# State space layer on one core: the product with C made for one channel tile at a time instead of for two

## The chip, the cores and the metric

One Trainium2 chip, one core of it. The metric is the device time of one execution in microseconds (us). TensorE is PE in the profile (PEld is its weight load), VectorE is DVE, ScalarE is ACT, GpSimd is POOL, SyncE is SP. "ACTq" and "SPq" are the DMA issues of those engines.

## What is computed

A Mamba-like block beside a gated feed-forward block, both added to the input. Batch 2, 1024 positions, width 512, inner width D = 1024, N = 16 states a channel, feed-forward width 1792:

```python
xn = layernorm(x)
u, gate = split(xn @ W_in.T)                  # 2 x 1024 channels
u = silu(conv4(u) + conv_b)                   # causal, 4 taps, by channel
dt, B, C = split(u @ Wx.T, [32, 48])          # 32, 16, 16, each rms-normed
delta = softplus(dt @ Wdt.T + dt_bias)
for t in range(L):
    state = exp(delta_t * A) * state + (delta_t * u_t) * B_t
    y_t = sum_n(state * C_t)
y = (y + u * D_param) * silu(gate)
out = x + y @ W_out.T + (silu(xn @ W_gate.T) * (xn @ W_up.T)) @ W_down.T
```

## The kernel before

Positions lie along the free dimension and channels on the 128 partitions. The 2048 positions are four chunks of T = 512 (an even chunk begins a sequence, an odd one goes on from the state kept by the chunk before it). The 1024 channels are eight tiles of 128, taken in pairs (Q = 2): so 4 x 4 = 16 pairs, and in each pair 16 steps, one for each state n: 256 steps. In what follows "stretch k" is the k-th of those 16 pairs.

One step s, for the tiles j = 0 and 1 of its pair:
- ScalarE makes the decay exp(delta * A[:, n]) into a PSUM bank `pA[j]` (`decay`, line 579), waiting for the scan of the step before on the same tile. In a step of an even chunk it also keeps the last column of both scans in `state` (`keep`, line 587, one copy for both tiles, behind both scans), and it orders the rows of B and C for later steps, spread over the partitions by DMA (`load_rows`, lines 596 and 602). A C row's load waits until the product that used its buffer is done (`s_c`, four buffers).
- The input of the scan, delta * u * B_n, is made into `unit[:, s % 6, j]` by VectorE for tile 0 (`b0`, line 745, from PSUM) and by GpSimd for tile 1 (`b1`, line 467).
- VectorE scans it in place with the decay, one tile at a time (`scan`, line 755), in an odd chunk from the kept state.
- GpSimd multiplies both tiles at once by the row of C (`times_c`, line 476, 128x1024), behind both scans, the kept state and the row. It signals one semaphore, `s_c`.
- TensorE adds the 16 products of a pair up in PSUM, by four transposing 128x128 matmuls a tile and step (`add_y`, line 909), behind `s_c`.

All else is side work, by name of its slots: UT and GT (projections to u and gate, line 938, two matmuls of 512 columns a slot, with the taps of the convolution on VectorE and ScalarE), UP (feed-forward gate and up, line 978, 16 matmuls of 256 columns a slot, with a tanh on ScalarE and two products on VectorE), DN (down projection, line 990, four matmuls of 512 columns a slot), WO, WP and WE (output projection, lines 1002 and 1011; WE alone needs the last pair's y and ends the kernel), SSM, DTT, Z (the way to delta, with `soft` and `soft.add`), YB and `y.e` (y out of PSUM, turned back and gated). Three PSUM banks (`pS`) are shared by all side jobs, in an order written down in `BANK_OF`; a job waits until the one before it in its bank is read out. Weights come over SP's queue in small rings (win, wgu, wd).

The order on every engine is fixed by hand: a table `SLOT` gives each piece of side work a tick, and each engine's program walks the ticks from FIRST to LAST and issues what is due. 16 ticks are half a step (h = tick // 16, step s = h // 2), so a pair has 512 ticks. A tick is a place in the order, not a time: an engine runs its list as fast as its waits let it. The main instructions have fixed places: scan(s, 0) at h = 2s and scan(s, 1) at 2s + 1; on ScalarE at h = 2s keep(s - 1), then decay(s, 1), then the rows' loads; on GpSimd b1(s + 1) at h = 2s and times_c(s - 1) at h = 2s + 1; on TensorE add_y(s, 0) at h = 2s + 5 and add_y(s, 1) at 2s + 6. SP's DMA issues stand at ticks that `load_slots` works out from the same table.

Of the kernel before, what the change touches and what calls it, by code (L numbers as in the profile page):

```python
# [36 lines left out]
FIRST, LAST = -513, 8406  # L37
# [9 lines left out]
    "DN.a": (1009, 1010, 1905, 1906, 3225, 3226, 4065, 4066, 5393, 5394, 6209, 6210, 7313, 7314, 7961, 7962,),  # L47
    "DTT": (-108, 1574, 3621, 5732,),
    "DTT.e": (-102, 1570, 3617, 5731,),
# [7 lines left out]
    "GT.g": (-20, 89, 473, 642, 1202, 1313, 1561, 1649, 1945, 2041, 2689, 2785, 3257, 3345, 3601, 3729, 4113, 4193, 4738, 4818,  # L57
        5081, 5457, 5721, 5841, 6265, 6457, 6817, 6881, 7321, 7489, 7649, 8228,),
    "GT.t": (-31, 65, 465, 641, 1201, 1313, 1553, 1635, 1937, 2025, 2691, 2785, 3249, 3345, 3585, 3713, 4097, 4193, 4741, 4817,
        5025, 5441, 5713, 5825, 6257, 6449, 6817, 6881, 7329, 7489, 7657, 8216,),  # L60
    "HD": (-465, -198, 1473, 3521,),
    "LN.r": (-479, -211, 2321, 4369,),
    "LN.s": (-513, -505, -497, -489, -291, -275, -248, -220, 1465, 1497, 1593, 1625, 3513, 3609, 3673, 3705,),
    "LN.x": (-465, -460, -455, -449, -198, -189, -184, -178, 2369, 2385, 2386, 2401, 4417, 4433, 4434, 4449,),
    "SSM": (-207, -200, -194, -187, -181, -174, -168, -161, 1505, 1506, 1507, 1508, 1509, 1510, 1537, 1538, 3521, 3553, 3554,
        3555, 3556, 3557, 3558, 3559, 5634, 5635, 5636, 5637, 5638, 5665, 5666, 5667,),
    "SSM.n": (1537, 3585, 5697,),
    "SSM.q": (-152, 1513, 3537, 5649,),
    "SSM.r": (-145, 1506, 3546, 5658,),
    "SSM.w": (-148, 1505, 3545, 5657,),  # L70
# [67 lines left out]
    "ud": (-344, -319, 82, 97, 657, 659, 1089, 1105, 1681, 1697, 2193, 2209, 2689, 2690, 3137, 3153, 3649, 3650, 4226, 4241,  # L138
        4738, 4739, 5185, 5186, 5681, 5697, 6258, 6273, 6786, 6801, 7265, 7266,),
    "y.e": (561, 578, 1058, 1059, 1633, 1634, 2114, 2129, 2609, 2625, 3089, 3090, 3620, 3633, 4161, 4162, 4657, 4658, 5137,  # L140
        5153, 5650, 5665, 6225, 6226, 6722, 6723, 7201, 7217, 7713, 7714, 8235, 8239,),
}


# [916 lines left out]
```

## Time and profile before

| what | value |
|---|---|
| median of 3 runs | 1139.91 us (1139.1 to 1142.42) |
| profiled execution, its own time | 1141.78 us |
| its span, first to last instruction | 1139.9 us |
| mean granted clock of TensorE | 0.981 |
| ScalarE busy | 647.2 us |

The span lies 1.9 us under the execution's own time. An engine's busy time is the time covered by its instructions; waits, semaphores and DMA issues don't count. PE's ends are modelled, so a busy PE is not PE at its peak. Idle time of an engine costs only where that engine sets the pace. In a list of instructions, "x3" behind a row means three like it merged, and a bracket gives the idle time before the instruction and what ended it.

### The profile page before, as it was taken

The numbers are of one execution on the slowest core, as the hardware profiler recorded it, in microseconds if no ns is written. First come the engines' busy times: TensorE is split into PE (matmuls) and PEld (weight loads), VectorE is DVE, ScalarE is ACT, GpSimd is POOL, SyncE is SP. The second block draws the span as 40 slices with busy tenths as digits, with TensorE's granted clock in tenths as the row PEclk, the third lists the DMA queues.
The fourth block names the chain that finished last, engine by engine and source line by source line (L and its number), as shares of the span: only waits on it lengthen the run. The fifth ranks groups of instructions, "written<-read, shape, count | busy, mean of one in ns | idle before, by whom it ended". The sixth has DMA issues, their size and how long they took to land.

```text
span 1139.9 us, 18875 instructions
## 1 busy us (share of the span) xinstructions
PE 1073.8 (94%) x5768; PEld 705.9 (62%) x5768; DVE 1012.5 (89%) x1300; ACT 647.2 (57%) x1149; POOL 1015.5 (89%) x625
## 2 busy tenths in 40 slices
PE   7789799999998999999899999899989999999997
PEld 4356555667565556667656566566765667667654
DVE  4558999999898899999989899989988898999993
ACT  4267474756656574564837575474665546465441
POOL 5139999988999997997999998899899999999992
PEclk9899899999999999999999999999999999999999
DMA  6457548555776775855576876675567787777784
GB/s 255 141 163 242 177 164 287 193 180 190 226 236 203 283 237 191 265 184 166 191 250 206 282 243 185 196 255 189 176 204 249 237 253 241 259 230 216 237 279 128
DMA packets 131684, 247.67 MB, mean 217 GB/s; under 512 B 15456, under 2 KB 15584, under 8 KB 130560
## 3 DMA queue, kind: packets, MB, share of 16 engines
q10 hardware_dynamic: 72576, 132.15, 36.9%
q1 hardware_dynamic: 59008, 114.32, 29.8%
q8 instruction: 47, 0.77, 0.3%
q14 instruction: 53, 0.43, 0.1%
HBM read 238.28 MB, written 8.13 MB: 216 GB/s over the span
## 4 chain that ended last, share of the span: by engine, by line
PE 34%; POOL 5%; DVE 4%; issue 4%; ACT 4%; DMA 1%; ACTq 1%; POOLq 0%; DVEq 0%; SPq 0%
PE pS L990 8%; PE pY L909 7%; PE pS L938 7%; PE pS L978 6%; POOL unit L476 3%; PE pS L1002 3%; DVE unit L755 2%; POOL unit L467 2%; PE pS L949 1%; ACT pA L579 1%; DVE unit L745 1%; ACTq L602 1%; DMA crow<-c_rows 1%; PE pS L1011 0%; ACT L676 0%
## 5 line engine op out<-in xcount | busy, mean ns | idle before, releaser
L476 POOL TENSOR_TENSOR unit<-unit,crow 128x1024 f32<-128x1024 f32 x256 | 605.3, 2365 | 44.1 <-ACT state L587 23.7
L579 ACT ACTIVATE pA<-delta,amat 128x512 f32<-128x512 f32 x512 | 352.5, 691 | 233.3 <-DVE unit L755 224.8
L755 DVE TENSOR_TENSOR_SCAN unit<-pA,state,unit 128x512 f32<-128x512 f32 x256 | 320.9, 1275 | 19.2 <-POOL unit L467 9.2
L755 DVE TENSOR_TENSOR_SCAN unit<-pA,unit 128x512 f32<-128x512 f32 x256 | 305.9, 1214 | 31.8 <-ACT pA L579 17.8
L467 POOL TENSOR_TENSOR unit<-du,brow 128x512 f32<-128x512 f32 x256 | 327.5, 1279 | 0.1
L909 PEld LDWEIGHTS pY<-ident,unit 128*128 128x128 f32 x2048 | 235.3, 142 | 114.4 <-POOL unit L476 59.8
L909 PE MATMUL pY<-ident,unit 128*128 128x128 f32 x2048 | 272.6, 276 | 22.2 <-POOL unit L476 21.4
L938 PE MATMUL pS<-xnT,win 128*128 128x512 f32 x512 | 245.1, 609 | 15.4 <-issue 12.0
L978 PE MATMUL pS<-xhi,wgu 128*128 128x256 f16 x896 | 202.2, 274 | 9.3 <-DVE gs L802 3.7
L990 PE MATMUL pS<-wd,hf 128*128 128x512 f32 x448 | 206.8, 598 | 0.7 <-DVE hf L856 0.6
L978 PE MATMUL pS<-xlo,wgu 128*128 128x256 f16 x896 | 202.2, 274 | 0.0
L745 DVE TENSOR_TENSOR unit<-pD,brow 128x512 f32<-128x512 f32 x256 | 172.3, 673 | 0.5
L938 PEld LDWEIGHTS pS<-xnT,win 128*128 128x128 f32 x512 | 92.3, 196 | 98.9 <-issue 91.9
L990 PEld LDWEIGHTS pS<-wd,hf 128*128 128x128 f32 x448 | 80.9, 192 | 78.9 <-issue 76.3
L1002 PE MATMUL pS<-wd,u 128*128 128x512 f32 x240 | 108.2, 593 | 0.4 <-issue 0.4
L978 PEld LDWEIGHTS pS<-xhi,wgu 128*128 128x128 f16 x896 | 88.1, 98 | 31.2 <-issue 12.7
L978 PEld LDWEIGHTS pS<-xlo,wgu 128*128 128x128 f16 x896 | 88.1, 98 | 21.9 <-issue 11.9
L700 ACT ACTIVATE th<-pS 128x256 f32<-128x256 f32 x112 | 42.4, 381 | 55.7 <-PE pS L978 48.4
L770 DVE SCALAR_TENSOR_TENSOR conv<-pS,cw,conv 128x510 f32<-128x510 f32 x64 | 47.3, 739 | 26.4 <-ACT conv L634 26.3
L1002 PEld LDWEIGHTS pS<-wd,u 128*128 128x128 f32 x240 | 43.2, 190 | 43.7 <-issue 42.5
L587 ACT COPY state<-unit 128x2 f32<-128x2 f32 x128 | 24.6, 192 | 50.6 <-DVE unit L755 50.0
L847 DVE SCALAR_TENSOR_TENSOR v<-th,pS 128x256 f32<-128x256 f32 x112 | 45.5, 408 | 3.2 <-ACT th L700 2.8
(94 smaller groups left out, 790.4 us busy)
## 6 DMA issues: line engine op xcount, KB each, us to landing
brow<-b_rows ACTq DMA_DIRECT2D x252, 256.0 KB, 3.9
crow<-c_rows ACTq DMA_DIRECT2D x252, 256.0 KB, 4.5
wgu<-w_gu SPq DMA_DIRECT2D x112, 256.0 KB, 4.5
wd<-wdn_rows SPq DMA_DIRECT2D x112, 256.0 KB, 4.6
wd<-w_out SPq DMA_DIRECT2D x68, 256.0 KB, 4.8
win<-w_in SPq DMA_DIRECT2D x64, 256.0 KB, 5.3
acc<-x SPq DMA_DIRECT2D x4, 1024.0 KB, 7.4
xin<-x SPq DMA_DIRECT2D x3, 1024.0 KB, 7.6
```

What stands on the lines that cost most here:

```text
L467: pool.tensor_tensor(unit[:, s % UNITS, 1], du1[:, k % 2], brow[:, s % BROWS], ALU.mult).then_inc(s_b1, 1)
L476: pool.tensor_tensor(unit[:, s % UNITS], unit[:, s % UNITS], crow[:, s % CROWS].unsqueeze(1).broadcast_to([P, Q, T]), ALU.mult).then_inc(s ...
L579: act.activation(pA[j][:], delta[:, k % 2, j], ACT.Exp, scale=amat[:, Q * p + j, n:n + 1]).then_inc(s_exp[j], 1)
L745: dve.tensor_tensor(unit[:, s % UNITS, 0], pD[:], brow[:, s % BROWS], ALU.mult).then_inc(s_b0, 1)
L755: dve.tensor_tensor_scan(unit[:, s % UNITS, j], pA[j][:], unit[:, s % UNITS, j], first, ALU.mult, ALU.add).then_inc(s_scan[j], 1)
L770: dve.scalar_tensor_tensor(to, x_u[:, 0:T - back], cw[:, j, tap:tap + 1], conv[:, i % 2, back:T], ALU.mult, ALU.add).then_inc(s_tap[tap], 1)
L847: dve.scalar_tensor_tensor(v[:, i % 2], th[:, i % 2], 1.0, ps("UP", i)[:, HB:T], ALU.add, ALU.mult).then_inc(s_v, 1)
L909: last = pe.matmul(pY[j][:, ts], unit[:, s % UNITS, j, ts], ident[:], is_transpose=True, start=False, stop=(n == N - 1 and t == TT - 1))
L938: last = pe.matmul(ps(kind, i)[:], win[:, k % WINS, part], xnT[:, c % 2, part], start=(part == 0), stop=(part == HT - 1))
L978: last = pe.matmul(ps("UP", i)[:, half * HB:(half + 1) * HB], wgu[:, i % WGUS, half, m], xx[:, m, f * HB:(f + 1) * HB], start=(m == 0 and ...
L990: pe.matmul(ps("DN", i, t)[:], hf[:, part, t * P:(t + 1) * P], wd[:, k % WDS], start=(part == 0), stop=(part == MT - 1)).then_inc(s_used, 1)
L1002: pe.matmul(ps(kind, i, t)[:], u[:, c % 2, part, (2 * f + t) * P:(2 * f + t + 1) * P], wd[:, k % WDS], start=(part == 0), stop=(part == PA ...
```

## The change

In `times_c` one product of 128x1024 becomes two of 128x512, one for each tile, each behind its own scan, its own kept state and the row of C. The second stands four ticks behind the first; side work of GpSimd can come between. The copy of the state is split in the same way, so there is a semaphore for each tile for "state kept" and for "C times state". A C row's load waits for both. VectorE's scan and TensorE's additions wait for their own tile's.

```diff
-        s_keep, s_c = sem("state_kept"), sem("c_times_state")
+        s_keep = [sem(f"state_kept{j}") for j in range(Q)]
+        s_c = [sem(f"c_times_state{j}") for j in range(Q)]
...
-            def times_c(s):
+            def times_c(s, j):
                 c, p, n, k = step(s)
-                pool.wait_ge(s_scan[0], s + 1)
-                pool.wait_ge(s_scan[1], s + 1)
+                pool.wait_ge(s_scan[j], s + 1)
                 if c % 2 == 0:
-                    pool.wait_ge(s_keep, kept(c, p, n))
+                    pool.wait_ge(s_keep[j], kept(c, p, n))
                 pool.wait_ge(s_crow[s % CROWS], rounds(s, CROWS))
-                pool.tensor_tensor(unit[:, s % UNITS], unit[:, s % UNITS],
-                                   crow[:, s % CROWS].unsqueeze(1).broadcast_to([P, Q, T]), ALU.mult).then_inc(s_c, 1)
+                pool.tensor_tensor(unit[:, s % UNITS, j], unit[:, s % UNITS, j], crow[:, s % CROWS], ALU.mult).then_inc(s_c[j], 1)
...
                 if within == 0 and late and 0 <= s - 1 < STEPS:
-                    times_c(s - 1)
+                    times_c(s - 1, 0)
+                if within == 4 and late and 0 <= s - 1 < STEPS:
+                    times_c(s - 1, 1)
...
-                if c % 2 == 0:
-                    act.wait_ge(s_scan[0], s + 1)
-                    act.wait_ge(s_scan[1], s + 1)
-                    act.copy(state[:, Q * p:Q * p + Q, n:n + 1], unit[:, s % UNITS, :, T - 1:T]).then_inc(s_keep, 1)
+                for j in range(Q if c % 2 == 0 else 0):
+                    act.wait_ge(s_scan[j], s + 1)
+                    act.copy(state[:, Q * p + j, n:n + 1], unit[:, s % UNITS, j, T - 1:T]).then_inc(s_keep[j], 1)
...
-                    act.wait_ge(s_c, k - CROWS + 1)
+                    act.wait_ge(s_c[0], k - CROWS + 1)
+                    act.wait_ge(s_c[1], k - CROWS + 1)
...
-                    dve.wait_ge(s_keep, kept(c, p, n))
+                    dve.wait_ge(s_keep[j], kept(c, p, n))
...
-                pe.wait_ge(s_c, s + 1)
+                pe.wait_ge(s_c[j], s + 1)
```

The whole of `SLOT` and `BANK_OF` is new as well (FIRST is one tick earlier). The fixed places of the main instructions stay. Of the last 512 ticks of the steps (7680 to 8191) the tables say:

```diff
     "DN": (...
-        7745, 7747, 7809, 7810, 7841, 7842, 7873, 7905, 7906, 7937, 7969,),
+        7601, 7617, 7649, 7650, 7681, 7697, 7713, 7745, 7761, 7793, 7809,),
     "GT": (...
-        7681, 7682, 8145, 8146, 8147, 8148,),
+        7874, 7875, 8002, 8017, 8033, 8034,),
-    "WE.a": (8289, 8314, 8339, 8364,),
+    "WE.a": (8248, 8273, 8298, 8323,),
-    "WP": (8001, 8002, 8003, 8004, 8005, 8006, 8081, 8082, 8083, 8084, 8085, 8086,),
+    "WP": (7889, 7905, 7937, 7953, 7969, 8001, 8049, 8065, 8097, 8113, 8129, 8161,),
```

Slots of TensorE's jobs that begin in the 512 ticks of each stretch, before and after, where they differ (all others are equal in number):

| stretch | UT | GT | UP | DN |
|---|---|---|---|---|
| 1 | | | 8, 7 | |
| 2 | | | 3, 5 | |
| 3 | | | 11, 9 | |
| 5 | 2, 1 | | 3, 4 | |
| 6 | 18, 19 | | 8, 7 | 6, 7 |
| 7 | | 8, 9 | 7, 8 | 8, 7 |
| 9 | 3, 0 | 5, 4 | 4, 6 | |
| 10 | 21, 24 | | 10, 7 | |
| 11 | | | 6, 7 | |
| 12 | | 8, 11 | 8, 7 | 12, 14 |
| 13 | | 8, 5 | 2, 7 | 2, 0 |
| 14 | | 11, 8 | 12, 8 | 7, 14 |
| 15 | | 7, 8 | 14, 13 | |
| 16 | | 6, 8 | | 14, 7 |

## Rows read from the trace of the kernel before

**Rows 1.** The page, part 1: busy time, share and instructions of each engine.
```profile
PE 1073.8 (94%) x5768; PEld 705.9 (62%) x5768; DVE 1012.5 (89%) x1300; ACT 647.2 (57%) x1149; POOL 1015.5 (89%) x625
```

**Rows 2.** Sixteen windows: PE, PEld, DVE, ACT, POOL busy us; clock, DMA share, GB/s.
```profile
84.10:144.80 60.70, 51.81 (x300) 36.68 (x299) 55.70 (x72) 37.00 (x73) 59.22 (x34) 0.89 0.64 213
144.80:206.60 61.80, 59.77 (x306) 38.00 (x304) 61.08 (x78) 39.62 (x77) 60.45 (x35) 1.00 0.67 222
206.60:277.70 71.10, 68.43 (x446) 49.96 (x444) 69.43 (x99) 44.07 (x88) 64.35 (x42) 1.00 0.55 179
277.70:342.40 64.70, 62.74 (x310) 38.69 (x310) 58.65 (x71) 39.60 (x72) 64.70 (x39) 1.00 0.75 230
342.40:404.60 62.20, 58.55 (x274) 34.93 (x275) 55.89 (x65) 38.33 (x59) 61.96 (x40) 1.00 0.73 244
404.60:472.00 67.40, 64.48 (x353) 42.35 (x352) 65.49 (x85) 39.17 (x69) 60.53 (x35) 1.00 0.67 218
472.00:545.90 73.90, 72.29 (x442) 51.30 (x441) 70.41 (x94) 42.71 (x73) 65.57 (x47) 1.00 0.58 191
545.90:610.70 64.80, 60.53 (x296) 37.47 (x294) 60.21 (x73) 37.25 (x56) 64.80 (x39) 0.97 0.73 239
610.70:672.80 62.10, 61.56 (x308) 38.13 (x306) 55.38 (x68) 40.44 (x78) 61.86 (x39) 1.00 0.75 242
672.80:742.00 69.20, 65.92 (x363) 43.65 (x364) 66.11 (x90) 41.87 (x84) 60.73 (x35) 0.98 0.62 194
742.00:808.50 66.50, 66.50 (x392) 46.53 (x390) 61.64 (x79) 38.75 (x76) 60.56 (x35) 1.00 0.68 219
808.50:878.00 69.50, 64.21 (x343) 42.31 (x342) 60.41 (x77) 42.22 (x79) 68.43 (x45) 0.98 0.67 213
878.00:938.20 60.20, 60.20 (x300) 37.78 (x299) 56.29 (x65) 31.94 (x48) 60.20 (x35) 1.00 0.75 240
938.20:1000.30 62.10, 59.80 (x365) 42.18 (x363) 58.04 (x74) 35.23 (x57) 60.52 (x36) 1.00 0.77 250
1000.30:1064.70 64.40, 62.66 (x420) 46.27 (x419) 60.30 (x82) 36.60 (x60) 60.74 (x36) 1.00 0.69 220
1064.70:1119.20 54.50, 54.42 (x220) 30.91 (x219) 51.94 (x55) 21.74 (x32) 54.27 (x30) 1.00 0.83 256
```

**Rows 3.** Groups by line: busy us, mean ns | idle us before them, what ended it.
```profile
L476 POOL TENSOR_TENSOR unit<-unit,crow 128x1024 f32<-128x1024 f32 x256 | 605.3, 2365 | 44.1 <-ACT state L587 23.7 <-issue 16.9 <-DMA brow<-b_rows 2.5
...
L587 ACT COPY state<-unit 128x2 f32<-128x2 f32 x128 | 24.6, 192 | 50.6 <-DVE unit L755 50.0
```

**Rows 4.** Timelines of DVE and POOL around 445 us: start us, us, instruction.
```profile
443.99 1.28 DVE L755 TENSOR_TENSOR_SCAN unit<-pA,state,unit 128x512 f32<-128x512 f32 x1
...
446.10 1.28 DVE L755 TENSOR_TENSOR_SCAN unit<-pA,state,unit 128x512 f32<-128x512 f32 x1
...
447.51 2.36 POOL L476 TENSOR_TENSOR unit<-unit,crow 128x1024 f32<-128x1024 f32 x1 [3.63 <-issue]
```

**Rows 5.** Timeline of POOL from 562 us on.
```profile
562.39 1.28 POOL L467 TENSOR_TENSOR unit<-du,brow 128x512 f32<-128x512 f32 x1
563.61 1.28 POOL L556 TENSOR_TENSOR du<-delta,u 128x512 f32<-128x512 f32 x1
564.84 2.36 POOL L476 TENSOR_TENSOR unit<-unit,crow 128x1024 f32<-128x1024 f32 x1
567.15 1.28 POOL L467 TENSOR_TENSOR unit<-du,brow 128x512 f32<-128x512 f32 x1
```

**Rows 6.** A piece of the chain, then PE's and POOL's timelines at the end.
```profile
542.41 1.75 PE pS L978 x16
...
1118.82 3.60 PE L938 MATMUL pS<-xnT,win 128*128 128x512 f32 x8
1122.25 3.22 PE L909 MATMUL pY<-ident,unit 128*128 128x128 f32 x28
...
1112.22 6.97 POOL L476 TENSOR_TENSOR unit<-unit,crow 128x1024 f32<-128x1024 f32 x3
```

More of the change, by code:

```diff
@@ L36 @@
 TICK = 16
[L37 removed]
+FIRST, LAST = -514, 8406
 SLOT = {
[6 rows of a table removed]
[L47 to L49 removed]
[7 rows of a table removed]
[L57 to L70, printed above, removed]
[6 rows of a table removed]
[L77 removed]
[5 rows of a table removed]
[L83 removed]
[5 rows of a table removed]
[L89 removed]
[18 rows of a table removed]
[L108 to L116 removed]
[3 rows of a table removed]
[L120 to L129 removed]
[3 rows of a table removed]
[L133 to L141 removed]
[6 rows of a table added]
+    "DN.a": (993, 994, 1889, 1890, 3201, 3202, 4057, 4089, 5377, 5378, 6113, 6137, 7169, 7170, 7809, 7811,),
+    "DTT": (-109, 1589, 3633, 5749,),
+    "DTT.e": (-103, 1570, 3619, 5730,),
[7 rows of a table added]
+    "GT.g": (-18, 90, 473, 634, 1177, 1273, 1537, 1633, 1953, 2105, 2681, 2754, 3249, 3313, 3569, 3641, 4097, 4185, 4787, 4866,
+        5049, 5441, 5745, 5841, 6161, 6242, 6778, 6841, 7361, 7449, 7865, 8025,),
+    "GT.t": (-32, 65, 417, 625, 1169, 1265, 1538, 1633, 1953, 2025, 2673, 2754, 3233, 3313, 3561, 3618, 4097, 4177, 4769, 4866,
+        5041, 5441, 5729, 5825, 6145, 6241, 6769, 6833, 7361, 7441, 7857, 8017,),
+    "HD": (-466, -199, 1441, 3457,),
+    "LN.r": (-480, -213, 2401, 4449,),
+    "LN.s": (-514, -506, -498, -490, -292, -276, -249, -221, 1465, 1497, 1529, 1593, 3481, 3673, 3681, 3682,),
+    "LN.x": (-466, -461, -456, -450, -199, -190, -185, -179, 2481, 2482, 2483, 2497, 4529, 4530, 4531, 4545,),
+    "SSM": (-208, -202, -195, -188, -182, -175, -169, -162, 1474, 1489, 1490, 1505, 1506, 1507, 1537, 1538, 3489, 3490, 3505,
+        3506, 3521, 3522, 3523, 3553, 5634, 5649, 5650, 5665, 5666, 5667, 5697, 5700,),
+    "SSM.n": (1553, 3585, 5713,),
+    "SSM.q": (-153, 1513, 3505, 5665,),
+    "SSM.r": (-146, 1507, 3545, 5666,),
+    "SSM.w": (-149, 1505, 3513, 5665,),
[6 rows of a table added]
+    "UP.h": (-114, -111, -103, -14, 33, 91, 153, 217, 281, 346, 409, 474, 545, 635, 833, 1025, 1041, 1108, 1116, 1236, 1239,
[5 rows of a table added]
+    "UP.t": (-141, -128, -114, -28, 17, 81, 129, 161, 225, 241, 369, 449, 529, 626, 817, 1009, 1025, 1105, 1122, 1233, 1249,
[5 rows of a table added]
+    "UP.v": (-119, -116, -108, -21, 25, 89, 145, 185, 249, 314, 377, 449, 537, 633, 825, 1017, 1026, 1106, 1113, 1234, 1237,
[18 rows of a table added]
+    "UT.c": (-391, -366, -341, -315, -290, -267, -236, -208, 193, 321, 513, 673, 1073, 1217, 1313, 1377, 2593, 2642, 2721,
+        2817, 2865, 3265, 3361, 3409, 4657, 4721, 4833, 4913, 4993, 5057, 5489, 5537,),
+    "UT.t": (-360, -334, -308, -278, -253, -224, -194, -174, 353, 497, 641, 769, 1123, 1250, 1347, 1411, 2641, 2689, 2753,
+        2850, 2977, 3298, 3394, 3442, 4705, 4770, 4865, 4962, 5025, 5153, 5522, 5571,),
+    "UT.u": (-352, -327, -301, -269, -243, -215, -186, -169, 353, 497, 641, 769, 1114, 1241, 1345, 1409, 2641, 2689, 2753,
+        2841, 2977, 3297, 3385, 3441, 4705, 4785, 4865, 4954, 5025, 5153, 5521, 5569,),
+    "WD": (-428, -403,),
+    "WE": (8278, 8291, 8303, 8316, 8328, 8341, 8353, 8366,),
+    "WE.a": (8248, 8273, 8298, 8323,),
[3 rows of a table added]
+    "WO.a": (2337, 2338, 2489, 2490, 4369, 4370, 4545, 4546, 6401, 6402, 6641, 6642,),
+    "WP": (7889, 7905, 7937, 7953, 7969, 8001, 8049, 8065, 8097, 8113, 8129, 8161,),
+    "WP.a": (7985, 7986, 8153, 8154,),
+    "XH": (-419, 1554, 3697, 5857,),
+    "XH.l": (-379, -371, -363, -355, 1585, 1681, 1682, 1813, 3809, 3829, 3841, 3861, 5877, 5878, 5889, 5909,),
+    "XT": (-443, -440, -437, -431, 97, 129, 130, 145, 2497, 2498, 2513, 2529, 4561, 4562, 4577, 4578,),
+    "XT.e": (-438, -434, -430, -425, 98, 99, 113, 145, 2513, 2514, 2537, 2538, 4585, 4593, 4594, 4609,),
+    "YB": (593, 609, 1105, 1153, 1588, 1665, 2145, 2161, 2657, 2673, 3169, 3233, 3650, 3682, 4177, 4225, 4753, 4770, 5249,
+        5313, 5698, 5699, 6210, 6241, 6722, 6753, 7234, 7297, 7841, 7842, 8259, 8267,),
+    "YB.y": (569, 577, 1115, 1121, 1553, 1625, 2161, 2170, 2642, 2649, 3129, 3193, 3617, 3649, 4209, 4217, 4738, 4753, 5217,
[3 rows of a table added]
+    "Z.e": (-85, -72, 1, 2, 545, 577, 1057, 1089, 1601, 1602, 2129, 2161, 2594, 2626, 3105, 3169, 3649, 3650, 4129, 4145, 4673,
+        4689, 5201, 5249, 5761, 5762, 6178, 6210, 6689, 6705, 7234, 7266,),
+    "du1": (-33, 85, 629, 1173, 1685, 2197, 2705, 3253, 3733, 4225, 4769, 5333, 5845, 6273, 6785, 7345,),
+    "soft": (-65, 33, 593, 1125, 1634, 2177, 2657, 3185, 3665, 4195, 4737, 5281, 5793, 6242, 6737, 7281,),
+    "soft.add": (-29, 81, 625, 1169, 1683, 2193, 2689, 3249, 3729, 4213, 4757, 5329, 5841, 6261, 6773, 7329,),
+    "ud": (-345, -320, 82, 97, 642, 643, 1153, 1185, 1571, 1665, 2145, 2146, 2691, 2692, 3137, 3138, 3633, 3730, 4225, 4257,
+        4801, 4802, 5169, 5170, 5666, 5681, 6274, 6289, 6785, 6786, 7235, 7265,),
+    "y.e": (530, 561, 1121, 1124, 1537, 1569, 2113, 2114, 2625, 2627, 3073, 3089, 3601, 3617, 4178, 4193, 4706, 4707, 5121,
+        5137, 5633, 5634, 6209, 6225, 6690, 6721, 7202, 7233, 7713, 7714, 8197, 8205,),
@@ L142 @@
 }
 BANK_OF = {
-    "DN": (1, 0, 0, 1, 0, 2, 2, 1, 2, 0, 2, 0, 1, 0, 0, 1,),
-    "DTT": (1, 2, 2, 0,),
-    "GT": (2, 0, 1, 1, 0, 0, 0, 2, 2, 2, 1, 2, 1, 0, 0, 0, 0, 0, 2, 2, 0, 2, 0, 2, 1, 1, 2, 1, 2, 1, 2, 0,),
+    "DN": (1, 0, 2, 1, 2, 1, 1, 2, 1, 0, 2, 0, 0, 1, 2, 1,),
+    "DTT": (1, 2, 1, 1,),
+    "GT": (2, 0, 0, 2, 2, 0, 2, 0, 2, 2, 2, 1, 2, 2, 2, 2, 0, 2, 1, 0, 0, 0, 2, 1, 1, 1, 0, 1, 1, 0, 0, 0,),
     "SSM": (0, 1, 1, 1,),
[10 rows of a table removed]
[10 rows of a table added]
 }
```

24 lines of the change are left out of this document (removed), and 122 rows, old and new, of tables (BANK_OF, SLOT).

## The prediction

> **What bounds the kernel now.** I read four views in this order: the page's busy totals, the busy time of each engine in sixteen stretches, POOL's groups and timeline, and the last microseconds.
>
> The totals name no bound: PE, DVE and POOL are all near 90% [rows 1]. So I cut the span where the last product with C of each group of 16 steps ends [rows 2]. From 84.1 to 1119.2 us that gives sixteen stretches, one for each pair of channel tiles, 1035.1 us in all. The reader is to see, line by line, which engine has no idle time left. POOL (last busy column) is idle for 1.48, 1.35, 6.75, 0.00, 0.24, 6.87, 8.33, 0.00, 0.24, 8.47, 5.94, 1.07, 0.00, 1.58, 3.66 and 0.23 us, together 46.2. In ten stretches it is idle for at most 1.6 us: there POOL sets the pace. In the third, sixth, seventh, tenth and eleventh PE or DVE does, with POOL idle for 6 to 8 us, and the fifteenth lies between. If every stretch had lasted as long as its busiest engine was busy, the sum would be 15.4 us less (1.5, 0.7, 1.7, 0, 0.2, 1.9, 1.6, 0, 0.2, 3.1, 0, 1.1, 0, 1.6, 1.7, 0.1): that is all that waits between the engines cost.
>
> What POOL waits for is one thing: the product of the step before, which needs both scans and the kept state. The groups put 44.1 us ahead of line 476, 23.7 of it on ScalarE's copy of the state [rows 3]. One wait labelled "issue" is the same in a chunk that needs no copy: the scans start at 443.99 and 446.10, 2.1 us apart since DVE does other work between them, and the product starts at 447.51, with the second scan's end [rows 4].
>
> **The split product, on POOL.** It removes 256 products of 128x1024 and adds 512 of 128x512. POOL's instructions overlap a little in the records, so I take the distance from start to start [rows 5]: 1.22 and 1.23 us from a 128x512 product (lines 467 and 556) to what follows, be it short or long, 2.31 us from a 128x1024 product. Two halves cost 2 x 1.225 = 2.45 us instead of 2.31: **0.14 us a step (0.135 before rounding, from here on), 2.16 us a stretch, 34.6 us in all**. The waits go from three or four ahead of a product to two or three ahead of each half. In [rows 5] lines 556 and 476, with three waits, start as soon behind a 128x512 product as the spacing says, and line 467, with two, behind a long one, so waits lie under the work in front of them and I cost them at nothing; without that cover the bound by durations, below, stands for them. Bounds of the price: by durations 1.28 x 2 - 2.365 = 0.19 us [rows 3, 5], and from below zero, if POOL hid the second start.
> The Trainium skill, Perfetto Trace Analysis, section GPSIMD Engine Instruction, says to time this engine by the spacing of starts, as its reported spans don't add up. The trace agrees: a span of 1.28 us starts 1.22 us before the next. By the durations the same sum as below would be 24.7 in place of 15.4 us.
>
> **What that costs the stretches.** A stretch with more POOL idle than 2.16 us can take the price up in it; another grows by the difference. With the idle times above: 0.68, 0.81, 0, 2.16, 1.92, 0, 0, 2.16, 1.92, 0, 0, 1.09, 2.16, 0.58, 0 and 1.93: **+15.4 us**. Bounds: +5.6 if every stretch also sank to its busiest engine (POOL's busy time raised by 2.16), +34.6 if the idle in the other stretches is a matter of waits that stay.
>
> **The earlier halves.** Tile 0's product can start with scan 0, and the wait for tile 1 begins one half product (1.225 us) later. Of the wait of 3.63 us in [rows 4] 2.1 us so goes. In the five stretches that PE or DVE paces this buys nothing: what is late next is the next scan or matmul. What it can give is a share of the 15.4 us between the stretches and their busiest engines; I take two thirds of it in the first, twelfth, fourteenth and fifteenth (5.9 us), where POOL is near the busiest engine and still waits: **-4 us** (bounds 0 and -15.4). TensorE's additions (line 909) get tile 0's half 1.2 us earlier, but they stand a whole step behind the product, and PE's idle time where POOL sets the pace is no cost, so I take nothing for it.
>
> **ScalarE.** 128 copies of the state become 256, at 192 ns each [rows 3]: +24.6 us on an engine that is busy for 647 of 1139.9 us [rows 1]. Queued behind the second copy are tile 1's decay of the next step and the loads of the b and c rows. The decay waited for the same scan already and has DVE's other scan and a product ahead of its use. I cost it at 0, with up to 0.19 us in each of 128 steps, +24.6, if that cover were gone. The c row's load now waits for the second half, which ends 0.135 us later than the whole did; it is ordered more than two steps ahead of its use.
>
> **The new orders.** The queues of SP, ScalarE, VectorE and TensorE are re-dealt. No instruction of theirs is added but the copies, so I count the slots of each 512 ticks. A slot of UP takes 1.75 us of PE, of UT or GT 0.86 (two matmuls at 3.43/8), of DN 1.72 [rows 6]. DVE's parts move with UP, up to five each way (the thirteenth), at 0.4 us, under its idle of 3.9; POOL's counts stay. On PE the eleventh stretch, in which PE has no idle, gets one UP more (+1.7); the second +2 UP (+3.5 against an idle of 2.0: 0.7 above POOL's new time); the seventh +0.9; the twelfth +4.3, taken up by 5.3 of idle; the thirteenth five UP more, three GT and two DN fewer, +2.7 on an engine with no idle there (0.6 above POOL's new time); the fourteenth +2.5, under POOL's new time. The tenth loses 2.7. The others change by under 1 us or lose some. Together 1.7 + 0.7 + 0.9 + 0.6, **+4 us** (bounds +1, with the tenth's 2.7 taken off, and +8, twice the sum, if waits come with the moved work).
>
> **The end.** The sixteenth stretch now has seven DN fewer and two GT more, -10.3 us of PE, and the WP groups stand earlier and spread out. Before, the last three products lie in 6.97 us from 1112.22 and end at 1119.2, while PE is still at a gate projection until 1122.25 and then has 28 additions, until 1125.5 [rows 6]: a backlog of 6.3 us. Without it the last four additions, about 0.6 us, follow the last product: **-5.7 us** (bounds 0 and -6).
>
> **Sum**: 15.4 - 4 + 4 - 5.7 = +9.7 us. The profiled execution took 1141.8 us around a span of 1139.9, so it would take 1151.5; the median shown is 1139.91, 1.9 below it. On the median that is **1150 us**. About 0.3%, 3.4 us, is what a measurement of this kernel can tell from no change.
>
> **Rivals.**
> *The same time (chance 0.13).* The halves loosen the waits so far that each stretch runs at its busiest engine: 5.6 - 5.7 = 0, 1140 us, or 4 us more with the order's term. For it: five stretches already run within 0.2 us of their busiest engine. Against it: the excess is largest where PE and DVE alternate (3.1 us in the tenth), and the change leaves both as they were.
> *Faster (0.12).* The split costs POOL less than spacing says, since the second half's start is hidden, and half of the excess goes: 0 - 7.7 - 5.7 = -13, 1127 us. With that half given back and the orders neutral it decides below 0.10 us a step, where the ten stretches take 10 us; at the full price even the whole 15.4 us would not do. Against it: two 128x512 instructions in a row on POOL stand 1.22 us apart in [rows 5].
> *The price is felt everywhere (0.15).* In the other six stretches POOL's idle is the lag between a scan and the product behind it, so a longer product moves all that follows: 34.6 - 5.7 = +29, 1169 us; half of that way, 1159 us. For it: the products start within 0.15 us of the scan in [rows 4]. Against it: while POOL waits, PE or DVE has no idle, and only POOL's work grows.
> *The orders don't hold (within the forecast's range).* PE's moved slots land where their DVE and ScalarE parts are not ready; PE would show waits on lines 978 and 990.
>
> **Chances and range.** The forecast's own case has 0.60 and reaches from 1143.5 to 1158. Faster by over 0.3%: 0.13; within 0.3%: 0.13; slower: 0.74. The range goes from 1137 (most of the same-time case) to 1164 (half of the price felt everywhere, with the durations' price); it leaves out the faster case and the upper end of the last.
>
> **What would show it.** Starts on POOL 1.22 to 1.23 us apart behind each half, with 3.68 us for a whole step in the POOL stretches; POOL busy above 1050 us; the fourth, eighth and thirteenth stretch about 2.2 us longer; the third, sixth, seventh and tenth as long as now; waits on the state's copy well under 23.7 us; additions ending within 1 us of the last product. Wrong would be: a half under 1.18 us or over 1.3, POOL with the same 46 us of idle, or a sixteenth stretch whose PE is still behind.

## The result, and the profile after

The changed kernel takes **1167.03 us** in the median of 4 runs (1165.55 to 1168.26); the kernel before took 1139.51 (1136.75 to 1142.42) beside it. The ratio is 1.0241, 95% interval 1.0212 to 1.0269: slower, as forecast, but by 27.5 us where 10 were forecast, and outside the range. The profiled execution took 1165.55 us around a span of 1163.7, 23.8 longer than before's; the rest of the 27.5 is that before's profiled execution stood 2.3 us over its median and this one 1.5 under.

The page's busy totals and two groups:

```profile
PE 1085.9 (93%) x5768; PEld 699.5 (60%) x5768; DVE 1014.2 (87%) x1300; ACT 658.2 (57%) x1277; POOL 1051.2 (90%) x881
```

```profile
L476 POOL TENSOR_TENSOR unit<-unit,crow 128x512 f32<-128x512 f32 x512 | 652.6, 1317 | 40.1 <-issue 20.0 <-ACT state L587 11.6 <-DVE unit L756 7.7
L587 ACT COPY state<-unit 128x1 f32<-128x1 f32 x256 | 41.8, 186 | 50.4 <-DVE unit L756 50.1
```

POOL is busy for 1051.2 us instead of 1015.5, and 40.1 us of idle time stand ahead of the product, against 44.1 [rows 1, 3]. The waits that the list puts down to the state's copy are down from 23.7 us to 11.6, but that is only the name. In the even chunks (stretches 1 to 4 and 9 to 12), where the state is kept, POOL has 25 waits of over 0.2 us ahead of a product, 31.6 us together: the 11.6 and all of the 20.0 labelled "issue". All but one of them end about 0.13 us after the product's own copy has ended, and 0.9 us or more after its own scan's. The same sum was 24.1 us before. POOL's timeline, start and length:

```profile
177.25 2.49 POOL L476 TENSOR_TENSOR unit<-unit,crow 128x512 f32<-128x512 f32 x2
179.71 1.26 POOL L468 TENSOR_TENSOR unit<-du,brow 128x512 f32<-128x512 f32 x1
180.93 2.49 POOL L476 TENSOR_TENSOR unit<-unit,crow 128x512 f32<-128x512 f32 x2
...
1140.98 1.43 POOL L468 TENSOR_TENSOR unit<-du,brow 128x512 f32<-128x512 f32 x1
1142.21 7.55 POOL L476 TENSOR_TENSOR unit<-unit,crow 128x512 f32<-128x512 f32 x6
```

Two halves take 2.46 us from start to next start, a step 3.68 to 3.69 (median of all steps, worked out from the trace: 3.69, before 3.55). The same sixteen stretches, cut at the last product of each (columns as in [rows 2]):

```profile
84.10:147.90 63.80, 51.60 (x305) 35.79 (x304) 58.10 (x75) 38.94 (x90) 61.41 (x50) 0.95 0.65 215
147.90:212.90 65.00, 60.75 (x300) 37.46 (x299) 60.28 (x74) 40.15 (x92) 62.61 (x52) 1.00 0.63 201
212.90:284.20 71.30, 68.45 (x449) 49.61 (x447) 68.03 (x98) 45.00 (x103) 66.61 (x59) 1.00 0.50 168
284.20:354.80 70.60, 63.24 (x304) 37.56 (x304) 59.33 (x73) 41.20 (x89) 67.11 (x56) 1.00 0.70 225
354.80:419.20 64.40, 62.63 (x290) 37.17 (x290) 56.36 (x66) 38.17 (x60) 64.16 (x56) 0.97 0.71 237
419.20:485.20 66.00, 65.18 (x339) 41.46 (x339) 63.90 (x82) 38.21 (x67) 62.74 (x52) 1.00 0.67 218
485.20:559.90 74.70, 73.86 (x450) 52.10 (x449) 70.52 (x96) 41.95 (x73) 67.90 (x64) 1.00 0.59 193
559.90:626.90 67.00, 61.37 (x294) 37.58 (x291) 61.17 (x74) 39.36 (x60) 67.00 (x55) 0.95 0.72 233
626.90:691.30 64.40, 61.21 (x332) 39.91 (x330) 56.19 (x69) 40.78 (x92) 64.16 (x56) 1.00 0.74 240
691.30:759.90 68.60, 65.47 (x338) 40.36 (x337) 65.56 (x86) 43.07 (x99) 62.77 (x52) 1.00 0.59 186
759.90:830.70 70.80, 66.55 (x389) 45.39 (x388) 61.60 (x81) 40.47 (x93) 62.96 (x52) 1.00 0.64 205
830.70:905.40 74.70, 71.35 (x371) 44.62 (x370) 61.76 (x79) 44.46 (x96) 70.74 (x62) 1.00 0.67 216
905.40:968.10 62.70, 62.55 (x347) 40.89 (x345) 57.92 (x73) 33.98 (x54) 62.70 (x52) 1.00 0.70 230
968.10:1030.70 62.60, 62.38 (x352) 41.30 (x352) 59.07 (x72) 34.59 (x56) 62.60 (x51) 1.00 0.79 258
1030.70:1093.20 62.50, 60.48 (x373) 42.35 (x372) 58.34 (x76) 36.11 (x58) 62.50 (x51) 1.00 0.70 218
1093.20:1149.80 56.60, 52.94 (x229) 29.93 (x227) 50.73 (x54) 21.79 (x33) 56.56 (x47) 1.00 0.68 220
```

The reader is to see two kinds of stretch. Where POOL is busy to the last tenth (8th, 13th) the stretch grew by 2.2 and 2.5 us: the price of the halves. The first grew by 3.1 and the second, fourth, eleventh and twelfth by 3.2, 5.9, 4.3 and 5.2, and in these four **no engine is busy throughout**: POOL, busiest or second there, lacks 2.4, 3.5, 7.8 and 4.0 us. (The changed kernel profiled a second time gives stretches up to 1.7 us longer or shorter, the eleventh 72.5 instead of 70.8; so one profile doesn't show a difference under 2 us in a single stretch.) PE's end shows the opposite:

```profile
1149.81 0.66 PE L910 MATMUL pY<-ident,unit 128*128 128x128 f32 x4 [0.57 <-POOL unit L476]
1150.31 0.60 PE L969 MATMUL pS<-ident,yT 128*128 128x128 f32 x4
```

PE waits for the half and is through with the additions 0.7 us after the last product, where it was 6.3 us behind before. From the last product to the end of the span it is 13.9 us, before 20.7 (1139.9 - 1119.2).

### The profile page after: what moved, and what is told of

It reads as the page before. It is cut to its first block and busy times, and to the rows that moved or that the text cites. A ratio compares the mean times of both kernels' runs of the same rounds, so it can differ in the third digit from the quotient of the medians.

```text
span 1163.7 us, 19259 instructions
## 1 busy us (share of the span) xinstructions
PE 1085.9 (93%) x5768; PEld 699.5 (60%) x5768; DVE 1014.2 (87%) x1300; ACT 658.2 (57%) x1277; POOL 1051.2 (90%) x881
## 5 line engine op out<-in xcount | busy, mean ns | idle before, releaser
L476 POOL TENSOR_TENSOR unit<-unit,crow 128x512 f32<-128x512 f32 x512 | 652.6, 1317 | 40.1 <-issue 20.0
L910 PEld LDWEIGHTS pY<-ident,unit 128*128 128x128 f32 x2048 | 239.0, 142 | 216.7 <-POOL unit L476 137.5
L910 PE MATMUL pY<-ident,unit 128*128 128x128 f32 x2048 | 305.7, 278 | 48.3 <-POOL unit L476 46.3
L756 DVE TENSOR_TENSOR_SCAN unit<-pA,state,unit 128x512 f32<-128x512 f32 x256 | 320.7, 1273 | 24.8 <-POOL unit L468 13.1
L468 POOL TENSOR_TENSOR unit<-du,brow 128x512 f32<-128x512 f32 x256 | 337.2, 1317 | 1.2 <-DMA brow<-b_rows 1.2
L756 DVE TENSOR_TENSOR_SCAN unit<-pA,unit 128x512 f32<-128x512 f32 x256 | 305.3, 1212 | 34.8 <-POOL unit L468 17.4
L939 PEld LDWEIGHTS pS<-xnT,win 128*128 128x128 f32 x512 | 87.9, 193 | 79.9 <-issue 71.7
L991 PEld LDWEIGHTS pS<-wd,hf 128*128 128x128 f32 x448 | 78.4, 191 | 66.3 <-issue 65.1
L1003 PE MATMUL pS<-wd,u 128*128 128x512 f32 x240 | 111.5, 594 | 0.8 <-issue 0.7
L979 PEld LDWEIGHTS pS<-xlo,wgu 128*128 128x128 f16 x896 | 88.1, 98 | 16.4 <-issue 6.0
L587 ACT COPY state<-unit 128x1 f32<-128x1 f32 x256 | 41.8, 186 | 50.4 <-DVE unit L756 50.1
```

Source lines behind the costliest of these rows:

```text
L468: pool.tensor_tensor(unit[:, s % UNITS, 1], du1[:, k % 2], brow[:, s % BROWS], ALU.mult).then_inc(s_b1, 1)
L476: pool.tensor_tensor(unit[:, s % UNITS, j], unit[:, s % UNITS, j], crow[:, s % CROWS], ALU.mult).then_inc(s_c[j], 1)
L756: dve.tensor_tensor_scan(unit[:, s % UNITS, j], pA[j][:], unit[:, s % UNITS, j], first, ALU.mult, ALU.add).then_inc(s_scan[j], 1)
L910: last = pe.matmul(pY[j][:, ts], unit[:, s % UNITS, j, ts], ident[:], is_transpose=True, start=False, stop=(n == N - 1 and t == TT - 1))
L939: last = pe.matmul(ps(kind, i)[:], win[:, k % WINS, part], xnT[:, c % 2, part], start=(part == 0), stop=(part == HT - 1))
L979: last = pe.matmul(ps("UP", i)[:, half * HB:(half + 1) * HB], wgu[:, i % WGUS, half, m], xx[:, m, f * HB:(f + 1) * HB], start=(m == 0 and ...
```

## The experiments

The kernel before ran beside each group on the same chip, with medians of 1142.79, 1141.91, 1142.15 and 1141.87 us. Where stretches are compared, their lengths are worked out from each trace as those above. A kernel whose tables are written more briefly has its lines 56 earlier (yT at 638, additions at 854, the product at 420).

**Group 1: the two parts apart.** The change has a part in the code (halves, copies, semaphores) and one in the tables.

*Halves with the old tables.* The changed kernel, but:

```diff
-SLOT, BANK_OF, FIRST of the changed kernel
+SLOT, BANK_OF, FIRST of the kernel before
```

> All of the change but its orders: halves, per-tile semaphores and copies, with the tables of ticks and banks of the kernel before. Theory P (the halves' price on GpSimd, about 0.15 us a step or 38 us, is felt in nearly every stretch, and the new orders are worth about nothing): 1160 to 1172 us, like the changed kernel. Theory O (only the ten stretches that GpSimd paces take up the price, and the rest of the loss comes with the new orders): 1148 to 1155 us, with the fourth, eleventh and twelfth stretch at most 2.5 us longer than before.

1159.61 us, ratio 1.0139 (1.0115 to 1.0163), just under theory P's range and well above theory O's. So 16.8 of the 27.5 us come with the halves and the remainder, some 8 to 11, with the tables.

*The whole product with the new tables.* The kernel before with the changed kernel's `SLOT`, `BANK_OF` and `FIRST`.

> The new tables of ticks and banks alone, with the product of both tiles whole as before. Theory P: within 5 us of the kernel before, either way. Theory O: 10 to 18 us slower than before, and again longest in the fourth, eleventh and twelfth stretch.

1227.83 us, 1.0728 (1.0701 to 1.0755). The tables alone cost 85 us, which neither theory foresaw. Its list of waits (us in all, times, longest):

```profile
PE pY L909 <- POOL unit L476: 85.8, 54, 6.1
POOL unit L476 <- ACT state L587: 83.6, 30, 10.6
...
ACT yT L693 <- PE pY L909: 30.4, 9, 9.6
```

PE waits for the product, with side work queued behind it, the readouts and ScalarE's other work wait for PE, and POOL for ScalarE: a ring. Before, the first two were 21.4 and 23.7 us. (The ring is read from this list; no run cuts it at one place.)

*Halves, both behind both scans.* The old tables, and

```diff
-                pool.wait_ge(s_scan[j], s + 1)
+                if j == 0:
+                    pool.wait_ge(s_scan[0], s + 1)
+                    pool.wait_ge(s_scan[1], s + 1)
```

(the same for the kept states).

> As the first of these (old orders, halves), but the first half waits for both scans and both kept states, so that the halves cost GpSimd their price and start no earlier than the whole product did. Both theories: 1160 to 1178 us. The distance to the run with early first halves is what the earlier start gives back: 4 us by the prediction, 0 to 2 us if the start of the product decides nothing.

1163.23 us, 1.018 (1.0154 to 1.0206): the early start is worth 3.6 us in the old tables (forecast 4), though the two intervals overlap. Without it the stretches show the price bare. The ten that POOL paces grew by 18.4 us together and the other six by 4.6, where 15.4 and 0 were forecast. And the early start gave its time back in the third, sixth, tenth, eleventh and fifteenth stretch (0.6, 1.3, 2.1, 0.5 and 1.4 us from this kernel to the one with early halves), in the first, twelfth and fourteenth none.

*Halves of 479 columns.* The old tables; this leaves out C for the last 33 columns of each chunk:

```diff
-unit[:, s % UNITS, j], unit[:, s % UNITS, j], crow[:, s % CROWS], ALU.mult)
+unit[:, s % UNITS, j, 0:479], unit[:, s % UNITS, j, 0:479], crow[:, s % CROWS, 0:479], ALU.mult)
```

> Old orders, halves with early starts, but each half multiplies only 479 of its 512 columns by C, so that two of them should stand about 2.31 us apart as one whole product did (the last 33 columns of each chunk are left without C). What is left is the earlier start without the price. Theory P: 1128 to 1140 us, no slower than before. Theory O: the same, since the orders are old ones. If it stays above 1150 us, both fall: then something else in the halves (waits, the copies on ScalarE, the semaphores) costs the time.

1140.33 us, 0.9978 (0.9963 to 0.9993). Its POOL timeline:

```profile
300.83 2.36 POOL L476 TENSOR_TENSOR unit<-unit,crow 128x479 f32<-128x479 f32 x2
303.15 1.28 POOL L468 TENSOR_TENSOR unit<-du,brow 128x512 f32<-128x512 f32 x1
304.37 2.37 POOL L476 TENSOR_TENSOR unit<-unit,crow 128x479 f32<-128x479 f32 x2
```

A pair of shortened halves takes 2.32 us from start to next start, as the whole product did (2.31), and a step 3.54. With the price gone, all that the old-table kernel lost is gone too, 19.3 us, and what stays of the early start is a gain of 0.2%.

**Group 2: where the tables' part arises.** *The changed kernel again.*

> The changed kernel once more, unaltered, so that the next three stand beside it on one chip: 1.021 to 1.027 times the kernel before. No theory speaks.

1166.57 us, 1.021 (1.0183 to 1.0238), by the ratios 8.1 us over the old-table kernel (groups are compared by ratios, since before's median differs between them). Stretch by stretch, between those two kernels in group 1's and the first profile, the new tables add 1.3, 2.4, 0, 3.6, 0, -1.9, 0, 0, 0.1, 1.0, 5.5, 2.6, 0.1, -1.0, -1.7 and -0.2, **11.9 us in all, and take off 6 at the end**. (The spans of these two profiles so differ by 5.9 us, less than the medians do.) What is lost lies in the even chunks, stretches 1 to 4 and 9 to 12, +16.5 us together; the odd chunks, which keep no state, take 4.6 off.

*Old tables up to tick 5200, new ones from there.*

> Halves, with the old tables up to tick 5200 (ten stretches) and the new ones from there, where both have begun the same work. By the stretches of the two whole runs: the old part takes 7 us less than in the changed kernel (the second stretch 2.4 and the fourth 3.6), the end keeps the 6 us that the new orders give back, so 1.015 to 1.019 times the kernel before. If the loss of a stretch depended on what came stretches earlier, it would not be the sum of the two parts.

1159.12 us, 1.0145 (1.0121 to 1.0168), just under the expected range. Its first ten stretches are within 0.5 us of the old-table kernel's, its last six within 0.3 of the changed one's: a stretch's loss belongs to its own stretch. From the eleventh on, the tables' losses and the gain at the end cancel; the 7.4 us to the changed kernel are the first ten's.

*Early readout in the old tables.* In both tables ScalarE copies each pair's y out of PSUM (`y.e`, yT) at the start of the next stretch; in the second, fourth, eleventh and twelfth the new ones do it up to six half steps earlier. Only this is moved, with two of VectorE's gatings of y (`YB.y`):

```diff
-    "y.e": (561, 578, ... 1633, 1634, ... 5137, 5153, 5650, 5665, ...
+    "y.e": (530, 561, ... 1537, 1569, ... 5121, 5137, 5633, 5634, ...
```

> The reverse: old orders with halves (1.0139 times the kernel before, when run), but the readout of y at the same four pair ends at the new, earlier ticks on ScalarE. Theory R: 6 to 12 us slower than that run, in the second, fourth, eleventh and twelfth stretch. Theory W: within 3 us of it.

1165.33 us, 1.02 (1.0173 to 1.0227): 7.0 us slower, by the ratios, than with the late readout. The waits on yT, of old tables, early readout and changed kernel:

```profile
ACT yT L694 <- PE pY L910: 4.9, 4, 2.0
```

```profile
ACT yT L638 <- PE pY L854: 16.6, 6, 5.3
```

```profile
ACT yT L694 <- PE pY L910: 17.4, 9, 6.1
```

ScalarE stands at the copy out of PSUM until PE has made the last additions, and its decays and its copies of the state queue behind it; POOL waits for the latter, 19.9 us in the even chunks instead of 13.6. The four stretches grew by 2.7, 2.1, 0.8 and 1.4 us. In size that is all of the second's loss, over half of the fourth's and twelfth's and little of the eleventh's, but the changed kernel need not lose it at the same place, as shown further down.

*Late readout in the new tables.*

```diff
-    "y.e": (530, 561, ... 1537, 1569, ... 5121, 5137, 5633, 5634, ...
+    "y.e": (561, 578, ... 1568, 1600, ... 5137, 5153, 5650, 5651, ...
```

> The changed kernel with ScalarE's readout of y (y.e) and VectorE's gating of it (YB.y) put later again, near the old ticks, at the ends of four pairs: 530, 561 to 561, 578; 1537, 1569 to 1568, 1600; 5121, 5137 to 5137, 5153; 5633, 5634 to 5650, 5651. Theory R (in the new orders ScalarE stands at the readout of y while TensorE and GpSimd are still at the last products of the pair, so that the decays behind it and the scans come late; this is what the second, fourth, eleventh and twelfth stretch lost, 14 us over the old orders): 7 to 12 us faster than the changed kernel. Theory W (the loss lies in where TensorE's UP, DN, UT and GT slots went, the readout only waits along): within 3 us of it.

1173.88 us, 1.0282 (1.0249 to 1.0316): slower than the changed kernel beside it by 7.3, where theory R wanted a gain and theory W no change. The fourth stretch's readout goes back only part of the way (to 1568 and 1600, the old ticks are 1633 and 1634), and it is this stretch, with 4.6 us, and the second, with 2.9, that grew.

```profile
ACT yT L638 <- PE pY L854: 11.4, 6, 6.1
PE pY L850 <- ACT yT L638: 5.2, 3, 2.1
```

Part of the wait has gone over to PE, whose first matmuls into pY for the next pair now wait for the copy. An early copy is enough to cost 7 us in the old tables, but in the new ones it can't be moved by itself.

**Group 3.** *Halves in the tenth and eleventh stretch alone* (`HALVES = set(range(144, 176))`, the old tables).

> Old orders; the product in halves, each behind its own scan, in the 32 steps of the tenth and eleventh stretch alone, whole in all others, with the state's copy split everywhere. In the run with halves throughout, these two stretches were 1.6 and 1.2 us shorter than in the kernel before and all others together 21 us longer. If a stretch's price and gain are its own: 2 to 4 us faster than the kernel before (0.9965 to 0.9985). If the split copies cost ScalarE time that matters: no faster.

1141.91 us, 0.9996 (0.998 to 1.0012): the gain of 2 to 4 us did not come. The two stretches take 67.6 and 65.3 us, 2.8 less than before's, though their halves add 32 x 0.14 = 4.5 us of POOL; but in the kernel with the split copies alone, below, the tenth takes 67.8 us without any halves, so only the eleventh's 1.2 may be theirs. The sum of all stretches is 0.5 more.

*The changed kernel, first half behind both scans* (the diff of the third kernel of group 1, in the new tables).

> The changed kernel, but with the first half behind both scans and both copies. In the old orders that cost 3.6 us. The new orders with the whole product were 86 us slower than the kernel before. If it is the start of the product that the new orders lean on, this takes 1195 to 1230 us; if it is the end of the first half, on which TensorE waits (a whole product ends 1.1 us after a first half), at most 1180 us.

1204.02 us, 1.0535 (1.0513 to 1.0557), within the first range. The early start is worth 3.6 us in the old tables and 37 in the new ones.

*The split copies alone*: the kernel before, two copies and semaphores for the state, one product that waits for both.

```diff
-                    act.wait_ge(s_scan[0], s + 1)
-                    act.wait_ge(s_scan[1], s + 1)
-                    act.copy(state[:, Q * p:Q * p + Q, n:n + 1], unit[:, s % UNITS, :, T - 1:T]).then_inc(s_keep, 1)
+                for j in range(Q if c % 2 == 0 else 0):
+                    act.wait_ge(s_scan[j], s + 1)
+                    act.copy(state[:, Q * p + j, n:n + 1], unit[:, s % UNITS, j, T - 1:T]).then_inc(s_keep[j], 1)
```

> The kernel before with the copy of the state split in two and nothing else changed (the whole product waits for both). The prediction costs it at 0: within 2 us of the kernel before. If the cover is gone: up to 25 us slower, 0.19 us in each of 128 steps.

1141.89 us, 0.9998 (0.9978 to 1.0018). ScalarE's copies take 42.0 us instead of 24.6, and nothing comes of it.

*Halves where the product had waited*: in the 41 steps in which it waited for over 0.3 us before.

> Old orders; halves in those 41 steps alone in which the whole product waited over 0.3 us in the trace of the kernel before, whole in the other 215. If the price is hidden where the product waits and the early start is what gives back, this keeps all of the gain without the price: 3 to 6 us faster than the kernel before (0.995 to 0.9975). If the waits only sit where VectorE or TensorE sets the pace, it gives no more than the two-stretch kernel, 0 to 3 us.

1144.45 us, 1.0014 (1.0001 to 1.0027), where both theories had it no slower. The halves' 41 x 0.14 = 5.7 us are mostly but not wholly repaid.

**Group 4: is it the side work between the two additions?** With the old tables 13 of 594 side slots of PE stand between tile 0's and tile 1's additions of a step, with the new ones 184 of 595. *170 of them half a step earlier, in the changed kernel* (for instance DN):

```diff
-    "DN": (..., 769, 785, 833, 849, 865, ...
+    "DN": (..., 769, 770, 833, 834, 865, ...
```

> In the new tables 184 of TensorE's side slots stand between the additions of tile 0 and of tile 1 of a step (13 in the old ones). Here 170 of them are moved half a step earlier, ahead of tile 0's additions, in the changed kernel with halves; nothing else moves. Theory I (a side matmul behind tile 0's additions waits for the product of its step, and ScalarE and VectorE for the side matmul, so the interleaving ties the side work to the products; this is the 10 to 12 us that the new orders cost): 8 to 14 us faster than the changed kernel. Theory S (the loss lies in which stretch has which slots, or in the readout alone): within 4 us of it.

1168.28 us, 1.0226 (1.0193 to 1.0259): no gain, as theory S had it. *The same, behind tile 1's additions* (785 becomes 801).

> The same 184 slots moved behind tile 1's additions of the same step instead. Theory I in its form that a side matmul is late because it waits for products: slower than the changed kernel, by 5 us or more, since it now waits for the second half as well. If only the number of switches between additions and side work counted: as fast as the kernel with the slots moved earlier.

1227.39 us, 1.0734 (1.0696 to 1.0771).

```profile
PE pY L854 <- POOL unit L420: 79.0, 68, 5.1
```

Side work that must first wait for the second half comes too late for those that need it: some 60 us. *The first of these regrouped tables with the whole product:*

> The product whole, the new tables with the 170 slots half a step earlier. With the new tables as they are the whole product was 86 us slower than the kernel before. Theory I: it falls to under half of that, below 1185 us. Theory S: it stays above 1210 us.

1187.68 us, 1.0395 (1.0339 to 1.0451), 38 less, by the ratios, than with the changed kernel's own tables: nearer to theory I, and in neither range. *The old tables with 170 slots moved between the two additions:*

> The reverse in the old tables, with halves: the first side slot of 170 half steps is moved from behind tile 1's additions to between the two tiles' additions, so 183 stand there. It waits for less than before (tile 0's half alone). Theory I with lateness as the cause: within 3 us of the old orders with halves (1.0139), or faster, since each of these slots only got earlier. If interleaving by itself costs (switches, tile 1's additions behind a side matmul, the late end of the pair): 5 to 15 us slower.

1156.9 us, 1.0124 (1.0093 to 1.0154), no loss against the old-table kernel's 1.0139. So slots between the additions are a part of what makes the new tables unfit for a whole product (38 of the 85 us), but not what makes them cost 12 us in the stretches with the halves. No kernel was clearly faster than the one before but the one that leaves work out.

## Why the prediction was off

It said +9.7 us on the profiled execution; the spans differ by 23.8: 18.7 from the halves in the stretches, 11.9 from the orders there, -6.8 at the end. By its own steps:

- **The price on POOL: right.** Spacing 1.23 us, step 3.69 against 3.55, so 0.14 us a step (forecast 0.135); 8th and 13th stretch +2.2 and +2.5; POOL busy 1051.2.
- **What the stretches take up: mis-sized, 7.6 us too little.** 23.0 without the early start, forecast 15.4. The price as measured, 2.26 a stretch, gives 16.4 by the same rule, 1.0 of it; in the ten POOL stretches another 2.0 came; and 4.6 in the other six, where POOL's idle took up 9 of 13.6 us and not all.
- **The earlier halves: right in size by luck**, 3.6 us between medians, forecast 4. The place was wrong. In the first, twelfth and fourteenth stretch the idle time had already been spent on taking up the price, which leaves these at POOL's own busy time plus 2.16; the two thirds taken off again (2.8 of the 3.9 us) can't be had there, and were not. The gain came in the third, sixth, tenth and eleventh, where the prediction said it buys nothing, and in the fifteenth. The halves with the old tables so cost 16.8 us (13.1 to 18.6), forecast 11.4.
- **ScalarE's copies: right for their own length**, which costs nothing with the old tables. Where they stand in ScalarE's queue, and that POOL waits for them there, was not priced, and this is what the next step ran into.
- **The end: right**, -6.8 us in the spans, forecast -5.7. The backlog behind the last product fell from 6.3 to 0.7 us, and nothing took its place.
- **The new orders: the step that failed.** Forecast +4 by counting PE's slots in each stretch; measured +11.9. The count was no guide even to the place. It had the thirteenth at +0.6 (0.1) and the twelfth at nothing (2.6); and the fourth, whose counts did not change, at nothing (3.6). It also left POOL out: the prediction names four re-dealt queues and says that POOL's counts stay. They do, but POOL's side work is re-dealt too.

What stands in place of that step: not how much work a stretch has, but **what ScalarE has queued ahead of the copy of the state, and what POOL has queued ahead of the product that waits for it**. In the four stretches POOL is idle for 17.7 us instead of 4.1 with the old tables, 13.6 of the 14.1 us that they lost, and all of its waits over 0.2 us there end with the product's own copy. Of the 17.7, 7.6 stand at one place, the first product behind the end of ScalarE's block of softplus (1.49, 3.28, 2.13 and 0.69 us); with the old tables POOL never waits there. The fourth stretch of the changed kernel, start, length and, in brackets, the idle time before:

```profile
294.79 1.21 DVE L756 TENSOR_TENSOR_SCAN unit<-pA,unit 128x512 f32<-128x512 f32 x1
...
295.04 0.60 ACT L646 ACTIVATE sig_g<-pS 128x512 f32<-128x512 f32 x1 [1.26 <-PE pS L939]
295.54 1.05 ACT L675 ACTIVATE delta<-delta 128x1024 f32<-128x1024 f32 x1
296.60 1.28 ACT L677 ACT_TABLE_LOAD   x1
297.90 1.06 ACT L677 ACTIVATE delta<-delta 128x1024 f32<-128x1024 f32 x1
298.97 1.28 ACT L580 ACT_TABLE_LOAD   x1
300.27 0.69 ACT L580 ACTIVATE pA<-delta,amat 128x512 f32<-128x512 f32 x1
...
300.89 0.27 ACT L587 COPY state<-unit 128x1 f32<-128x1 f32 x2
...
301.20 1.27 POOL L476 TENSOR_TENSOR unit<-unit,crow 128x512 f32<-128x512 f32 x1 [3.28 <-issue]
302.43 2.27 POOL L499 TENSOR_TENSOR xlo<-xnT,xhi 128x512 f16<-128x512 f32 x2
```

The scan whose result this product multiplies ended at 296.00. Its copy of the state stands on ScalarE behind the whole block and a decay, and the product starts as soon as the copy is through. With the old tables, at the same step:

```profile
290.18 1.09 ACT L675 ACTIVATE delta<-delta 128x1024 f32<-128x1024 f32 x1
...
292.82 3.43 POOL L499 TENSOR_TENSOR xlo<-xnT,xhi 128x512 f16<-128x512 f32 x3
...
293.55 0.27 ACT L587 COPY state<-unit 128x1 f32<-128x1 f32 x2
...
296.17 2.41 POOL L548 TENSOR_TENSOR delta<-delta,relu 128x1024 f32<-128x1024 f32 x1
298.49 1.31 POOL L476 TENSOR_TENSOR unit<-unit,crow 128x512 f32<-128x512 f32 x1
```

The block is as long (4.7 to 4.9 us with two table loads). But the copy comes before the second table load and the decay, 3.4 us after the block's start instead of 5.4, and ahead of the product POOL has 5.7 us of side work: three subtractions for `xlo` (the part of xn that 16 bits leave over, for UP) and `soft.add`, line 548. The new tables put two of the subtractions and `soft.add` behind the product (from ticks 1666 to 1668 to ticks 1681 to 1683; the product has 1680). That ScalarE waits 1.26 us for a gate projection in front of the block is not what sets the two apart: in both kernels the block starts within 0.2 us of the same step's half product on POOL.

The eleventh shows POOL's part alone. Here the block has the same tick in both tables, and the copy ends 2.1 to 2.2 us behind the block in both. New tables, then old:

```profile
783.99 0.27 ACT L587 COPY state<-unit 128x1 f32<-128x1 f32 x2
...
784.29 1.27 POOL L476 TENSOR_TENSOR unit<-unit,crow 128x512 f32<-128x512 f32 x1 [2.13 <-issue]
785.52 2.36 POOL L548 TENSOR_TENSOR delta<-delta,relu 128x1024 f32<-128x1024 f32 x1
```

```profile
773.88 2.35 POOL L548 TENSOR_TENSOR delta<-delta,relu 128x1024 f32<-128x1024 f32 x1
776.19 1.26 POOL L476 TENSOR_TENSOR unit<-unit,crow 128x512 f32<-128x512 f32 x1
```

With the old tables `soft.add` (tick 5313) fills the time until the copy is made; with the new ones (5329) it stands behind the product (5328), and POOL first waits for 2.13 us and then does it. In all, POOL's idle time in the eleventh is 7.8 us against 2.6, a difference of 5.2 where the stretch lost 5.5. Another part of it stands behind the early readout:

```profile
759.45 0.59 ACT L694 COPY yT<-pY 128x512 f32<-128x512 f32 x1 [2.68 <-PE pY L910]
...
762.41 2.51 POOL L476 TENSOR_TENSOR unit<-unit,crow 128x512 f32<-128x512 f32 x2 [1.25 <-issue]
```

The early readout, tried alone in the old tables, costs 7.0 us over the four stretches. That is half of the 14.1 in size, but not a share of them that adds up with the rest: in the changed kernel's fourth stretch POOL waits only 0.21 us near the readout, where that trial has 2.0. **Open** is whether putting `soft.add` and the subtractions back ahead of the product, or the block a half step later, would give these waits back. All of this is read from the traces; no run moves them, and of the runs that keep the new tables every one keeps these slots where they are.

Of the rivals, *the price is felt everywhere* names 1169 us, near the result, for a reason that holds only in part: without the early start the six other stretches took up two thirds of the price and let a third, 4.6 us, through. A time that fits doesn't carry its mechanism. *The orders don't hold* was the right rival, but I placed it on PE's lines 978 and 990 (979 and 991 now), which show waits of at most 1 us, and gave it no price beyond the forecast's range. Its waits stand on POOL's products in the even chunks (24.1 us before, 13.6 with halves and old tables, 31.6 with the new ones), on ScalarE's yT (5.9 before, 17.4 now) and on PE's additions (21.4, 33.0 and 46.3). Two signs misled. "POOL with the same 46 us of idle": it is 41.2, but with the old tables 29.9, and the tables brought the remainder back. "Waits on the state's copy well under 23.7 us": so by the list's name, and not by what the products waited for.

From the Trainium skill, Perfetto Trace Analysis, section GPSIMD Engine Instruction, I took the rule to time POOL by the spacing of starts. The trace agrees, and more clearly than before: durations would give 1.32 x 2 - 2.365 = 0.27 us for the split, the spacing 0.14, and by 0.14 the bare stretches come out within 2 us of what the ten measured.

## What to carry to other kernels

Splitting an instruction on the engine that sets the pace costs its fixed part every time, here 0.14 us in 3.55; the earlier start must give that back where the engine waits, so count those waits first. Where in-order queues are re-dealt by hand, don't add up work by stretch: find the long blocks and the waits that stand, on each other engine, directly ahead of what the pacing engine needs, and look at whether the pacing engine has side work queued ahead of that wait or behind it. An order is fitted to its wait structure, and a change that needs both new code and new tables should be measured as four kernels (before, code alone, tables alone, both), since here the tables cost 85 us with the old code and 8 to 11 with the new.
